# Local attention and MLP of a layer in one stream: the engine barrier between them is left out, and the first MLP block's statistics and the w1 split stand among the last two attention tiles

## The diff under test

On each engine `local` and `mlp_phase` become one function `layer`, without drain and without the `attn_end` barrier. The mean, squares and variance of MLP block 0 and the split of the first half of w1 are put between, into and behind the last two attention steps; the split of the second half of w1 follows. The Gelu table load of ScalarE stands behind the last step. What the barrier ordered is now ordered by waits on `sq_done`, `x_added` and `wo_ready`. In the scratch space SQ and QK change places with `out_lo1`. The inner `step` of the MLP is renamed `block`. Unchanged functions and renamed counters are left out.

```diff
 # SyncE, layers
-                    sp.wait_ge(attn_end, FREE + p * 4 + 4)
+                    sp.wait_ge(wo_ready, (p + 1) * NT)
                     sp.wait_ge(w2_pad, p + 1)
 # TensorE
-                step(NT, 0, False, True, True)
-                step(NT + 1, 1, False, False, True)
-                for c in range(KD):
-                    pe.wait_ge(x_added, W(1, NT - 4 + c, 1) + 1)
-                    project_out(NT - 2, c, 1)
...
+                step(NT, 0, False, True, True)
+                pe.wait_ge(sq_done, W(1, NT - 1, 1))
+                mean(0, True)
+                step(NT + 1, 1, False, False, True)
+                var(0, True)
+                for c in range(KD):
+                    pe.wait_ge(x_added, W(1, NT - 4 + c, 1) + 1)
+                    project_out(NT - 2, c, 1)
+                turn(0)
                 pe.wait_ge(mlp_w, (p + 1) * 16 * MLP_LOADS)
-                mean(0, True)
-                var(0, True)
-                turn(0)
-                pe.wait_ge(w1_low, p + 1)
-                step(0, True, True)
+                pe.wait_ge(w1_low, (p + 1) * KD)
+                block(0, True, True)
...
-                    local(p)
-                    pe.drain().then_inc(attn_end, 1)
-                    pe.wait_ge(attn_end, FREE + p * 4 + 4)
-                    mlp_phase(p)
+                    layer(p)
 # ScalarE, inside the attention step, ahead of the copy to OT_hi
+                    if t0 == NT:
+                        w1_split(0)
+                    if t0 == NT + 1:
+                        square(0)
...
+                def w1_split(k):
+                    if k == 0:
+                        act.wait_ge(mlp_w, (p + 1) * 16 * MLP_LOADS)
+                    nc.scalar.activation(w1_hi[:, k, :], w1_sb[:, k, :], ACT.Copy).then_inc(w1_high, 1)
+                step(NT, 0, False, True, True, NT)
+                step(NT + 1, 1, False, False, True, NT + 1)
+                nc.scalar.preload_act_table(ACT.Gelu)
+                w1_split(1)
                 affine(0, True)
 # VectorE
+                def w1_split(k):
+                    dve.wait_ge(w1_high, p * KD + (k + 1))
+                    tt(w1_lo[:, k, :], w1_sb[:, k, :], w1_hi[:, k, :].bitcast(F32), ALU.subtract).then_inc(w1_low, 1)
+                step(NT, 0, False, True, True)
+                dev(0)
+                w1_split(0)
+                step(NT + 1, 1, False, False, True)
+                ve(0)
+                for c in range(KD):
+                    x_add(NT - 2, c)
                 dve.wait_ge(mlp_w, (p + 1) * 16 * MLP_LOADS)
-                dev(0)
-                dve.wait_ge(w1_high, p + 1)
-                tt(w1_lo, w1_sb, w1_hi.bitcast(F32), ALU.subtract).then_inc(w1_low, 1)
-                ve(0)
                 hn0(0, True)
+                w1_split(1)
                 hn_low(0)
 # GpSimd
+                wait_alone(pool, x_added, W(1, 3, 1))
                 sums(0, True)
+                step(NT, 0, False, True, True)
+                squares(0, True)
+                step(NT + 1, 1, False, False, True)
+                rsqrt(0)
+                wait_alone(pool, wo_ready, (p + 1) * NT)
                 nc.gpsimd.memset(w2_sb[:, RESTC, :], 0.0).then_inc(w2_pad, 1)
-                squares(0, True)
-                rsqrt(0)
+                wait_alone(pool, x_added, (p + 1) * NT)
                 with pool.Fori(1, NB) as n:
```

More of the change, by code:

```diff
@@ L163, in macaron @@
         T2 = cut.take(2 * INNER)
+        SQ = cut.take(2 * INNER)
+        QK = cut.take(2 * INNER)
         out_lo1 = placed("out_lo1", cut.at, OUTS)
@@ L167, in macaron @@
         OT_hi, OT_lo = ([z.rearrange("p (t k n) -> p t k n", t=2, n=P) for z in zs] for zs in ((outs[:, 0], outs[:, 1]), (outs[:, 2], out_lo1)))
-        SQ = cut.take(2 * INNER)
-        QK = cut.take(2 * INNER)
         hT_hi, hT_lo = (placed(f"ht_{part}", cut.at + i * 2 * KD * P, 2 * KD * P).rearrange("p (b k n) -> p b k n", b=2, k=KD)
@@ L277, in macaron @@
         mlp_w = sem("mlp_w")
-        attn_end = sem("attn_end")
         mlp_end = sem("mlp_end")
@@ L381, in macaron @@
         FREE = 1
-        START_FREE = [x_turned, x_kept_act, x_kept_dve, y_kept_act, y_kept_dve, y_turned, attn_end, mlp_end, l_out, c_kept]
+        START_FREE = [x_turned, x_kept_act, x_kept_dve, y_kept_act, y_kept_dve, y_turned, mlp_end, l_out, c_kept]
         START_FREE_DMA = y_out + [mt_in]
@@ L795, in norm, with layer @@
                 skewed(pe, step)
-            def local(p):
+            def layer(p):
                 def W(k, t, i):
@@ L916, in local, with M @@
                         step(i + r, r, True, True, True)
-                step(NT, 0, False, True, True)
-                step(NT + 1, 1, False, False, True)
-                for c in range(KD):
-                    pe.wait_ge(x_added, W(1, NT - 4 + c, 1) + 1)
-                    project_out(NT - 2, c, 1)
-            def mlp_phase(p):
-                def W(k, n, i):
+                def M(k, n, i):
                     return (p * NB + n) * k + i
                 def mean(n, first):
-                    pe.wait_ge(xs_ready, W(1, n, 1))
+                    pe.wait_ge(xs_ready, M(1, n, 1))
                     if not first:
-                        pe.wait_ge(m_hn0, W(1, n - 1, 1))
+                        pe.wait_ge(m_hn0, M(1, n - 1, 1))
                     mm(banks[:, 0, :], mean_w, XS, start=True, stop=True).then_inc(m_mean, 1)
                 def var(n, first):
-                    pe.wait_ge(dss_ready, W(1, n, 1))
+                    pe.wait_ge(dss_ready, M(1, n, 1))
                     if not first:
-                        pe.wait_ge(m_ve, W(1, n - 1, 1))
+                        pe.wait_ge(m_ve, M(1, n - 1, 1))
                     for r in range(4):
@@ L941, in turn @@
                 def turn(n):
-                    pe.wait_ge(m_rs, W(1, n, 1))
+                    pe.wait_ge(m_rs, M(1, n, 1))
                     for r in range(4):
@@ L948, in up @@
                     if c >= 2:
-                        pe.wait_ge(ag_done, W(NC, n, c - 1))
+                        pe.wait_ge(ag_done, M(NC, n, c - 1))
                     elif not first:
-                        pe.wait_ge(ag_done, W(NC, n - 1, c + 5))
+                        pe.wait_ge(ag_done, M(NC, n - 1, c + 5))
                     for s in (1, 0):
@@ L971, in down @@
                         if c == 0 and not first:
-                            pe.wait_ge(y_added, W(2, n - 1, ch + 1))
+                            pe.wait_ge(y_added, M(2, n - 1, ch + 1))
+                        if c == 0 and first and ch:
+                            pe.wait_ge(x_added, W(1, NT - 1, 1))
                         if ch == 0:
-                            pe.wait_ge(ag_low, W(NC, n, c + 1))
+                            pe.wait_ge(ag_low, M(NC, n, c + 1))
                         if c == RESTC:
@@ L985, in down, with block @@
                             last.then_inc(w2_ready, 1)
-                def step(n, first, ahead):
-                    pe.wait_ge(m_hn_lo, W(1, n, 1))
+                def block(n, first, ahead):
+                    pe.wait_ge(m_hn_lo, M(1, n, 1))
                     if ahead:
@@ L1001, in step @@
                     down(n, first)
-                pe.wait_ge(mlp_w, (p + 1) * 16 * MLP_LOADS)
-                mean(0, True)
-                var(0, True)
-                turn(0)
-                pe.wait_ge(w1_low, p + 1)
-                step(0, True, True)
+                step(NT, 0, False, True, True)
[7 more added lines that the diff above has]
+                turn(0)
+                pe.wait_ge(mlp_w, (p + 1) * 16 * MLP_LOADS)
+                pe.wait_ge(w1_low, (p + 1) * KD)
+                block(0, True, True)
                 with pe.Fori(1, NB - 1) as n:
-                    step(n, False, True)
-                step(NB - 1, False, False)
+                    block(n, False, True)
+                block(NB - 1, False, False)
             def layers(n, half):
@@ L1287, in local, with M @@
                     step(s, s % 4, True, True, True, s)
[L1288 to L1292, removed]
+                def M(k, n, i):
                     return (p * NB + n) * k + i
                 def square(n):
-                    act.wait_ge(m_dev, W(2, n, 2))
+                    act.wait_ge(m_dev, M(2, n, 2))
                     nc.scalar.activation(DSQ, DV, ACT.Square).then_inc(m_sq, 1)
                 def affine(n, first):
-                    act.wait_ge(m_hn0, W(1, n, 1))
+                    act.wait_ge(m_hn0, M(1, n, 1))
                     if not first:
-                        act.wait_ge(m_hn_lo, W(1, n - 1, 1))
+                        act.wait_ge(m_hn_lo, M(1, n - 1, 1))
                     for k in range(KD):
@@ L1311, in high @@
                     z = P if c != RESTC else 64
-                    act.wait_ge(ag_done, W(NC, n, c + 1))
+                    act.wait_ge(ag_done, M(NC, n, c + 1))
                     if c == 0 and not first:
```

(46 more changed lines are left out.)

## What the kernel has to compute

```python
def _layer(x, wqkv, qs, ksc, wo, lg, lb, w1, b1, w2, b2):
    h = shift_token(x)                      # second half of the channels comes from the token before
    q, k, v = jnp.split(h @ wqkv, 3, axis=-1)
    q = l2norm(to_heads(q)) * qs            # 8 heads of 64
    k = l2norm(to_heads(k)) * ksc
    q, k = rotary_xpos(q, k)
    o = local_attention(q, k, v)            # windows of 128, each looks one window back
    x = x + o @ wo
    h = shift_token(x)
    mu = h.mean(-1, keepdims=True)
    var = h.var(-1, keepdims=True)
    h = (h - mu) / jnp.sqrt(var + 1e-05) * lg + lb
    a, g = jnp.split(h @ w1 + b1, 2, axis=-1)
    return x + (a * gelu(g)) @ w2 + b2      # hidden width 682

x = x + 0.5 * ffn(_layernorm(x))            # ffn: _layer for l in range(DEPTH)
x = x + attn(_layernorm(x))
x = x + 0.5 * ffn(_layernorm(x))
```

## The kernel as it stood

| | before |
|---|---|
| time, median of 3 (us) | 4104.85 (4101.76 to 4106.88) |
| profiled execution: its own time, span (us) | 4109.85, 4108.0 |
| busy share of the span: TensorE, VectorE, ScalarE, GpSimd | 92%, 67%, 60%, 37% |
| mean granted TensorE clock over the span | 0.959 |
| window 500 to 540 us: TensorE busy, granted clock | 20.45 of 40 us, 0.77 |
| window 3830 to 3870 us: TensorE busy, granted clock | 21.76 of 40 us, 0.53 |
| window 855 to 895 us: TensorE busy, granted clock | 40.00 of 40 us, 1.00 |

### Profiler output for the unedited kernel

How to read it: one execution, slowest core, us unless ns; L and a number is a source line. 1 busy time by engine, 2 the same in 40 slices (tenths; PEclk the granted TensorE clock), 3 DMA queues, 4 the chain that set the end, 5 groups by cost and what they waited for, 6 DMA issues and landing times. The chain is left out here.

```text
span 4108.0 us, 81533 instructions
## 1 busy us (share of the span) xinstructions
PE 3762.9 (92%) x25936; PEld 2696.6 (66%) x25936; DVE 2749.1 (67%) x6332; ACT 2473.2 (60%) x4829; POOL 1522.6 (37%) x1334
## 2 busy tenths in 40 slices
PE   5999989899979779999999999979999898999797
PEld 4888868688868543444444444338887686888685
DVE  3888745788855537777677777348887557888454
ACT  2777744577754223666666666737777445777443
POOL 1766611466631122112111111116665115666211
PEclk8999999999989887999999999999999999999798
DMA  4000010000000100000000000020000100000002
GB/s 144 1 0 0 1 50 0 16 0 0 0 8 0 44 2 3 3 3 4 3 4 3 4 2 4 2 97 1 0 0 0 50 0 16 0 0 0 8 0 82
DMA packets 43297, 56.99 MB, mean 14 GB/s; under 512 B 19825, under 2 KB 35009, under 8 KB 42305
## 3 DMA queue, kind: packets, MB, share of 16 engines
q1 hardware_dynamic: 43072, 54.16, 3.9%
HBM read 39.98 MB, written 12.59 MB: 13 GB/s over the span
## 5 line engine op out<-in xcount | busy, mean ns | idle before, releaser
L1712 DVE TENSOR_REDUCE arena<-banks 128x1 f32<-128x512 f32 (+3 forms) x1280 | 718.2, 606 | 308.2 <-PE banks L1084 155.9
L1404 ACT ACTIVATE arena<-banks 128x1024 f32<-128x1024 f32 (+3 forms) x640 | 553.8, 894 | 280.4 <-PE banks L1132 148.2
L1277 ACT ACTIVATE local_space<-local_space 128x256 f32<-128x256 f32 x1024 | 601.4, 589 | 186.5 <-DVE local_space L1561 186.5
L1084 PE MATMUL banks<-arena 96*128 96x512 bf16 (+3 forms) x1280 | 426.1, 368 | 38.8 <-ACT arena L1390 19.2
L815 PE MATMUL banks<-wq_hi,ht_hi 128*128 128x512 f32 x768 | 305.6, 398 | 56.8 <-POOL wo_lo L1824 46.3
L1084 PEld LDWEIGHTS banks<-arena 96*128 96x128 bf16 x1280 | 116.6, 98 | 364.6 <-DVE arena L1712 194.2
L1132 PE MATMUL banks<-arena 108*128 108x512 bf16 (+3 forms) x1280 | 352.1, 349 | 1.6 <-ACT arena L1404 1.2
L1808 POOL TENSOR_TENSOR local_space<-local_space,half_neg 128x8 f32<-128x8 f32 x128 | 210.9, 1648 | 347.8 <-DVE local_space L1571 281.9
L1556 DVE CUSTOM_DVE_ANT_0 local_space<-banks,const 128x256 f32<-128x256 f32 x800 | 291.3, 420 | 46.8 <-PE banks L877 46.5
L1804 POOL TENSOR_TENSOR local_space<-local_space 128x1024 f32<-128x1024 f32 x128 | 304.6, 2380 | 5.6 <-DVE local_space L1504 4.9
L1625 DVE SCALAR_TENSOR_TENSOR local_space<-banks,layer_space,local_space 128x512 f32<-128x512 f32 (+1 forms) x192 | 143.8, 749 | 239.8 <-PE banks L961 158.9
(11 more groups left out here) (172 smaller groups left out, 8579.0 us busy)
## 6 DMA issues: line engine op xcount, KB each, us to landing
resid<-XB SPq DMA_DIRECT2D x2, 4098.0 KB, 12.3
layer_space<-in_tables SPq DMA_DIRECT2D x4, 2048.0 KB, 15.7
layer_space<-in_L_ffn_wqkv SPq DMA_DIRECT2D x4, 1536.0 KB, 11.3
XB<-resid SPq DMA_DIRECT2D x12, 512.0 KB, 7.7
layer_space<-in_L_ffn_w SPq DMA_DIRECT2D x8, 640.0 KB
arena<-in_L_attn_x SPq DMA_DIRECT2D x8, 512.0 KB, 4.9
out<-arena SPq DMA_DIRECT2D x8, 512.0 KB, 3.0
XB<-resid SPq DMA_DIRECT2D x4, 513.0 KB, 5.8
```

What stands on the lines that cost most here:

```text
L1084: last = mm(bank[:, 0:w], QT[own][0:KS, h, (4 * qb + r) * P:(4 * qb + r + 1) * P], KTc[own][0:KS, h, kc * BLK:kc * BLK + w], start=True, s ...
L1277: nc.scalar.activation(S[:, h, :], S[:, h, :], ACT.Exp, bias=NMX[:, h:h + 1], scale=RN[:, rn, h:h + 1], accum_out=SUM[:, h:h + 1]).then_in ...
L1404: nc.scalar.activation(PR[:, t % 2, 2 * hp:2 * hp + 2, 0:w], banks[:, 2 * hp:2 * hp + 2, 0:w], ACT.Exp, scale=CSCALE).then_inc(e_done, 1)
L1712: nc.vector.reduce_max(MXP[qb % 2][:, r * HG + h, kc:kc + 1], banks[:, bank_of(kind, it), 0:w], AX.X).then_inc(s1_max, 1)
```

## On the chip

The edit saved 1.3% of the run time.

| | before | after |
|---|---|---|
| time, median (us), same chip | 4105.86 (4101.76 to 4110.61) | 4053.06 (4050.05 to 4053.38) |
| profiled execution: its own time, span (us) | 4109.85, 4108.0 | 4052.88, 4051.1 |
| TensorE busy | 92% | 92% |
| mean granted TensorE clock over the span | 0.959 | 0.967 |

The ratio is 0.9869, with a 95% interval of 0.9852 to 0.9886: faster by 52.8 us.

A forecast was written before the change was run, and what follows sets the result against it. TensorE, busy over most of the span, waits at four attention-to-MLP passages for a serial chain. 11 us per layer (44) plus 1 per layer for the clock gives 48 us: 4057 us, 8 in 10 between 4044 and 4070.

The forecast's parts named there:

- The chain, 11.6 us per layer, less 0.6: Passage from attention to MLP: work up to the transpose leaves the serial chain, hn_lo 11.6 us earlier; net 11 per layer.
- The variance ahead of the last projections, 0.6 us taken off: TensorE, in order: the variance, 2.02 us at low clock, stands before the last two output projections, costing 0.6 us.
- The idle time of VectorE and ScalarE would take the moved pieces: Last attention steps: VectorE's 2.82 us idle before the reciprocal and ScalarE's 2.09 before the OT_hi copy hold moved work.
- 1 us per layer from the clock that comes back sooner: Around the MLP start: TensorE idles less, so its granted clock of 0.77 may recover sooner, gaining 1 us per layer.
- The way to a time that is not lower: Last attention tile: moved pieces and GpSimd's sum of squares delay it by 11 us; about 4110 us; slower 0.03.

## Review

### Why the prediction was right

The prediction said: TensorE, busy over most of the span, waits at the four passages from attention to MLP for one serial chain over all engines, and the change moves most of that chain under the last two attention tiles; 44 us from that and 4 us from the clock, 4057 us in all, 4044 to 4070. Measured were 4053.06 us. The mechanism held. That the total came so near is in part luck: the chain gave 51.8 us where 44 stood, and the 4 us for the clock were not found apart from the chain.

**The main cause** is that the statistics of the first MLP block no longer run alone. From the last residual add of attention to the low part of the first normalised block, four passages took 74.3 us before and 22.5 us after: 51.8 us, beside 52.8 us between the medians. With the barrier taken out and all pieces left behind attention the kernel took 4087.8 us; with the statistics early and the w1 split behind, 4055.0 us. So 32.8 us of the gain come with the early statistics (31.6 us in the four passages of the two traces, of which 1 to 1.5 us may be the place of the w1 split). The w1 split is not the cause: with half of it early and the statistics behind, the kernel took 4087.8 us, no less than with both behind. Nor is the barrier by itself: put back behind early statistics and early split, it left the kernel at 4059.7 us and added 0.78 us per passage in the trace.

**The chain, 11.6 us per layer, less 0.6.** The forecast measured the chain in the first layer, 18.1 us, and left in it the way from the transpose to the low part of the first normalised block, 6.7 us, beginning 0.3 us ahead of the end of the last residual add. Right in kind, too small: the passages shortened by 13.0 us per layer. Three sizes were off. The transpose was taken at its duration in the trace before, 1.11 us; after, it took 0.60 us at the full clock (0.5 us). It began 0.6 us ahead of the end of the add, not 0.3. And the first layer's 18.1 us were taken for all four; the others had 18.9, 18.3 and 19.0 (0.5 us on average).

**The variance ahead of the last projections, 0.6 us taken off.** Measured about 0.1 us: from the reciprocal of the last tile to the end of the last residual add the first layer took 11.33 us before and 11.43 after. TensorE's matmuls had waited 0.53 us for VectorE's residual add just there; after, the variance, 1.03 us long, stands at this place, and the next projection follows the one before it by 0.64 us. So the variance fell mostly into that wait and beside its neighbours.

**The idle time of VectorE and ScalarE would take the moved pieces.** Right: in the first layer deviations (1.28 us) and half of the w1 low part (1.62 us) end just before the reciprocal of the last tile, which the exponentials held back anyway.

**1 us per layer from the clock that comes back sooner.** As a gain beside the chain this term was not found. TensorE's work behind the first normalised block did not end sooner: the time from there to the split of w2 in the first MLP block was 36.1 us over the four layers before and 37.0 after, so 0.9 us more and not 4 less. In the first layer of both kernels the first w1 matmul of block 0 takes 1.42 us and the next one 0.63, against 0.39 later: the low clock is still there when the MLP begins. What a better clock gave lies inside the chain: the transpose 0.60 us instead of 1.11. The trace before also has an attention tail (from the last tile's squares on ScalarE to the last residual add) of 37.5 us in the fourth layer, at a granted clock of 0.73, against 32.0 us at 0.95 after. As far as the runs show, that is not the change's doing: in the traces of the other four kernels this tail took 30.3 to 31.3 us, and 31.1 us with all the statistics behind attention.

**The way to a time that is not lower**, moved pieces that delay the last tile's chain by as much as they save, did not come about. The attention tail grew by 1.05 us in the first layer and 0.7 in the third and fell in the others. In the first layer only 0.1 us of that lies behind the reciprocal of the last tile; the rest lies ahead of it, where the granted clock was 0.79 from 494 to 502 us, against 1.00 in the kernel before. With the statistics early and the w1 split behind, the clock stayed at 1.00 through this tail, and it took 30.46 us, against 30.34 before: the moved pieces cost about 0.1 us. The early half of the w1 split costs nothing that is seen: in the fourth layer after, the tail ahead of the reciprocal took 18.98 us, against 19.01 in the first layer before. The sum of squares didn't delay the low output part either: it ended at 514.90, and GpSimd then waited 0.5 us for ScalarE.

**What the barrier was worth** was not parted from the order of the work in the forecast. Taking it out without moving anything between the attention steps gave 15.2 us (18.9 us in the four passages of the trace), more than the 3 to 7 us that had been expected before that run. Its trace shows why, in the first layer: the mean no longer waits for the barrier, the last residual add and the GpSimd sum (2.0 us), the w1 low part is made by two instructions and GpSimd's sum of squares gets in between (1.5 us), and the variance ran at a better clock (0.9 us). So a part of these 15.2 us belongs to the halved split. They shorten the same chain that the early statistics hide: with the barrier put back behind the early pieces, most of the gain stayed all the same (4059.7 us).

### What to carry to other kernels

Where one stage ends in a pipeline that only drains, list which pieces of the next stage depend on data that is long finished, and put them in program order where each engine's trace notes idle time; the gain here was the length of the serial chain that was taken out, times how often the passage comes, and it didn't show in the busy shares. The barrier was cheap where the work that can be done early already stood ahead of it (0.78 us per passage, 0.11 us from the last add to the next work) and dear by the order that it forced, so removing it without moving work among the attention steps brought only a part of the gain (15.2 of 52.8 us, some of it from the halved w1 split). Before moving a bulky piece, look whether it is last on the chain: the 3 us w1 split could stay behind for 0.33 us per layer, because it lay beside another engine's work.

### What the runs showed of the hardware that had not been expected

GpSimd's sum of squares (two inputs and the output in SBUF, 128x512) took 2.85 us in the kernel before, where VectorE's subtraction for the w1 low part (also two inputs in SBUF, one instruction of 3.08 us) had begun 1.35 us ahead of it, and 1.27 us after the change, where no such instruction ran. In the kernel before the subtraction ended at 525.99 us and the sum at 527.11, 1.12 us behind it, about the time that the sum takes undisturbed. With the barrier taken out and the subtraction in two halves the sum took 1.38 us and the two halves 4.22 us together, 1.62 and 2.68 us: the sum got in between, and the second half waited. So in these traces the instruction that began first held the other up, and its length set for how long. The Trainium skill, "SBUF — State Buffer", section "Who interferes with whom", says the same: a VectorE instruction with two inputs in SBUF and a GpSimd instruction that reads SBUF share a port that one of them holds for the whole instruction. The traces agree in the times above; the port itself is not seen in them.

The low clock at these passages followed the stretch in which TensorE waited. In the first layer before, TensorE had 7.6 us of work between 522 and 542 us, and the granted clock was 0.50 throughout, the lower of its two levels. After, TensorE had no work from 521.3 to 527.2 us; the clock was 0.68 from 522 to 526 us, 0.50 from 526 to 530 and 0.97 from 530 to 534. So behind the wait that is left the MLP still begins at the low clock: the first w1 matmul of block 0 took 1.42 us and the next one 0.63 in both kernels, against 0.39 later.
